# The last expert's rows are put to their tokens by matmuls with zeros and ones, and the other experts' sum is loaded back beside it

### What is the reference?

```python
def ffn(hidden_states, gate_w, Wg, Wu, Wd, Sg, Su, Sd):   # E = 16, C = 256
    scores = softmax(flat_x @ gate_w.T).T
    topk_weight, topk_idx = top_k(scores, C)
    xg = flat_x[topk_idx]
    g = einsum('ecd,eid->eci', xg, Wg)
    u = einsum('ecd,eid->eci', xg, Wu)
    h = gelu(g) * u
    eo = einsum('eci,edi->ecd', h, Wd) * topk_weight[..., None]
    flat_out = zeros_like(flat_x).at[topk_idx.reshape(-1)].add(eo.reshape(-1, d))
    shared = gelu(hidden_states @ Sg.T) * (hidden_states @ Su.T) @ Sd.T
    return flat_out + shared

x = layernorm(x + ffn(x, ...))
```

### What was edited?

The last expert's rows no longer go through the scatter. While that expert's hidden tiles are made, VectorE compares a row of numbers 0 to 2047, made by GpSimd, with the token numbers of the expert's 256 rows, which gives a matrix of zeros and ones (`last_spread`). The reload of `acc` waits for the first fifteen experts only and comes in two halves. The last expert's down matmuls put each half of the rows into a PSUM tensor of its own; ScalarE scales a half into a high part and VectorE makes the low part. Then 64 matmuls with `last_spread` put the rows to their tokens, VectorE adds each pair of token tiles to the reloaded rows and takes their statistics, GpSimd makes two more values for each group, and ScalarE normalises. Apart from this, in cross-attention the rows of ones of the later query blocks are waited for block by block, and a small copy of the last expert's token numbers stands ahead of the copy of all.

```diff
@@ -1085,7 +1084,7 @@
                     for n in range(1, NB):
                         sp.wait_ge(parts_out[n], 32)
                     for n in range(1, NB):
-                        stack_ones(sp, s, s.q_later[n][:, :, :], ones_in)
+                        stack_ones(sp, s, s.q_later[n][:, :, :], stacked[n])
                 if 1 <= it < NB:
                     stack_queries(sp, s, it, s.q_later[it][:, :, :], slice(0, PAIRS), stacked[it])
             sp.wait_ge(rows_in, 16 * G * NIT)
@@ -1203,10 +1202,8 @@
                 if kind == "chunk" and what == 2 * NCH:
                     pe.wait_ge(k_stacked, 16 * K_STACK_DMAS)
                     pe.wait_ge(stacked[0], 16 * (2 * len(Q_PARTS) + 2))
-                if kind == "chunk" and what == NG * NCH:
-                    pe.wait_ge(ones_in, 32 * (NB - 1))
                 if kind == "chunk" and what and what % (NG * NCH) == 0:
-                    pe.wait_ge(stacked[what // (NG * NCH)], 16 * 2 * len(Q_PARTS))
+                    pe.wait_ge(stacked[what // (NG * NCH)], 16 * (2 * len(Q_PARTS) + 2))
                 buffer_free(entry)
                 if kind == "chunk":
                     max_chunk(what)
@@ -1609,7 +1606,8 @@
         w_parts_at = [{n: sb(f"w_parts{p}_{n}", [P, 2, WORDS], F32R) for n in WEIGHTS} for p in (1, 0)][::-1]
         all_stats = sb("all_stats3", [P, NT, 6])
         mvs = sb("mvs3", [P, NT, 2])
-        scale = sb("scale3", [P, 2, NT])
+        scale = sb("scale3", [P, 3, NT])
+        last_token = sb("last_token", [P, CT])
         x_ps = ps("xg_ps", [P, KD, CAP])
         gu_ps = [ps(f"gu_ps{i}", [P, 2, CAP]) for i in range(4)]
         d_ps = [ps(f"d_ps{i}", [P, CT, D]) for i in range(2)]
@@ -1678,13 +1676,20 @@
         tick = sem("tick")
         added = sem("added")
         rows_out_free = sem("rows_out_free")
-        back = [sem(f"rows_back{i}") for i in range(NB)]
+        back = [sem(f"rows_back{i}") for i in range(2)]
         step = sem("n3_step")
         norm_step = sem("n3_norm_step")
         var_ready = sem("var_ready3")
         scale_ready = sem("scale_ready3")
         normed = sem("normed")
         stored = sem("stored")
+        spread_made = sem("last_spread_made")
+        sum_ready, sum_taken = sem("last_sum_ready"), sem("last_sum_taken")
+        LAST = E - 1
+        column = s.w_raw["gate"][:, 0:T].bitcast(I32)
+        last_spread = w_parts_at[0]["gate"]
+        last_rows = xgT[:, 0, :, :, :]
+        SPREAD_PIECES = 4
         rows = lambda ap: ap.rearrange("(t p) d -> p t d", p=P)
 
         def split_pieces(e, p, first, last, split):
@@ -1703,9 +1708,10 @@
                 for n, name in enumerate(WEIGHTS):
                     sp.wait_ge(w_low, W_ALL * (e - 1) + W_PIECES * (n + 1))
                     load_weight(sp, s, name, e)
-            sp.wait_ge(added, 16 * CT * E)
-            for n in range(NB):
-                sp.dma_start(s.act[:, QT * n:QT * (n + 1), :], rows(s.acc)[:, QT * n:QT * (n + 1), :]).then_inc(back[n], 16)
+            sp.wait_ge(added, 16 * CT * LAST)
+            for n in range(2):
+                half = slice(NT // 2 * n, NT // 2 * (n + 1))
+                sp.dma_start(s.act[:, half, :], rows(s.acc)[:, half, :]).then_inc(back[n], 16)
             for n in range(NB):
                 sp.wait_ge(normed, QT * (n + 1))
                 sp.dma_start(rows(s.out)[:, QT * n:QT * (n + 1), :], s.act[:, QT * n:QT * (n + 1), :]).then_inc(stored, 16)
@@ -1792,13 +1798,16 @@
             with pool.Fori(2, E // 2) as pair:
                 for p in range(2):
                     expert(pair, p)
+            pool.wait_ge(w_low, W_ALL * LAST + W_PIECES)
+            pool.iota(column, pattern=[[1, T]], base=0, channel_multiplier=0).then_inc(const_step, 1)
             scatter(E - 2, 0, 2 * E - 2)
-            scatter(E - 1, 1, 2 * E - 1)
             link = chain(pool, norm_step)
             for n in range(NB):
                 part = slice(QT * n, QT * (n + 1))
                 pool.wait_ge(var_ready, n + 1)
-                norm_scale(pool, link, norm_consts(s, QT), mvs[:, part, 1], scale[:, 0, part], scale[:, 1, part]).then_inc(scale_ready, 1)
+                link(norm_scale(pool, link, norm_consts(s, QT), mvs[:, part, 1], scale[:, 0, part], scale[:, 1, part]))
+                link(pool.tensor_tensor(scale[:, 2, part], mvs[:, part, 0], scale[:, 1, part], ALU.mult))
+                pool.tensor_scalar(scale[:, 2, part], scale[:, 2, part], -1.0, None, ALU.mult).then_inc(scale_ready, 1)
 
         def shared_piece(pe, kind, at, part):
             if kind == "gate_up":
@@ -1868,10 +1877,38 @@
                                       start=(i == 0), stop=(i == FT - 1))
                 mm.then_inc(d_ready, 1)
 
+            def down_last():
+                pe.wait_ge(w_low, W_ALL * E)
+                for c in range(CT):
+                    pe.wait_ge(out_ready, LAST + 1 + c)
+                    for i in range(FT):
+                        if c == 0:
+                            pe.wait_ge(h_low, FT * LAST + i + 3)
+                        mm = products(pe, d_ps[1 - c][:, c, :], both(lambda a: hidden[:, a, i, c * P:(c + 1) * P]),
+                                      both(lambda a: w_parts_at[1]["down"][:, a, i * D:(i + 1) * D]),
+                                      start=(i == 0), stop=(i == FT - 1))
+                    mm.then_inc(d_ready, 1)
+
+            def add_last():
+
+                pe.wait_ge(h_ready, FT * E + 4)
+                pe.wait_ge(spread_made, SPREAD_PIECES)
+                pe.wait_ge(x_low, E + 1 + CT)
+                for t in range(NT):
+                    if t >= 8 and t % 2 == 0:
+                        pe.wait_ge(sum_taken, t // 2 - 3)
+                    for n, (a, c) in enumerate(((0, 0), (0, 1), (1, 0), (1, 1))):
+                        mm = pe.matmul(gu_ps[t // 2 % 4][:, t % 2, :], last_spread[:, c, t * P:(t + 1) * P], last_rows[:, a, c, :],
+                                       start=(n == 0), stop=(n == 3))
+                    if t % 2:
+                        mm.then_inc(sum_ready, 1)
+
             def expert(pair, p, last=False):
                 gate_up(pair, p)
-                if not last:
-                    turn_rows(pair + p, 1 - p)
+                if last:
+                    down_last()
+                    return
+                turn_rows(pair + p, 1 - p)
                 down(pair, p)
 
             pe.wait_ge(s.x2T_taken, NT // 2)
@@ -1935,6 +1972,7 @@
                     expert(pair, p)
             expert(E // 2 - 1, 0)
             expert(E // 2 - 1, 1, last=True)
+            add_last()
 
         def on_scalar(act):
             def split_rows(e, p):
@@ -2002,6 +2040,15 @@
                     expert(pair, p)
             expert(E // 2 - 1, 0)
             expert(E // 2 - 1, 1, last=True)
+            for c in range(CT):
+                act.wait_ge(d_ready, E + 1 + c)
+                act.activation(last_rows[:, 0, c, :], d_ps[1 - c][:, c, :], ACT.Identity,
+                               scale=xg[:, 1, c, D + LAST:D + E]).then_inc(x_high, 1)
+            for t in range(NT):
+                if t % QT == 0:
+                    act.wait_ge(scale_ready, t // QT + 1)
+                act.activation(s.act[:, t, :], s.act[:, t, :], ACT.Identity, bias=scale[:, 2, t:t + 1],
+                               scale=scale[:, 1, t:t + 1]).then_inc(normed, 1)
 
         def on_vector(dve):
             dve.sem_inc(h_ready, 4)
@@ -2031,6 +2078,15 @@
                     ins = dve.tensor_scalar(rows_out[:, p, c, :], d_ps[p][:, c, :],
                                             xg[:, p, c, ds(e + D, 1)], None, ALU.mult)
                 ins.then_inc(out_ready, 1)
+
+            def spread_last(n):
+                c, half = divmod(n, 2)
+                cols = slice(half * T // 2, (half + 1) * T // 2)
+                if n == 0:
+                    dve.wait_ge(gu_ready, FT * LAST)
+                    dve.wait_ge(const_step, CONST_STEPS + 1)
+                dve.tensor_scalar(last_spread[:, c, cols], column[:, cols], last_token[:, c:c + 1], None,
+                                  ALU.is_equal).then_inc(spread_made, 1)
 
             def expert(pair, p, last=False):
                 e = 2 * pair + p
@@ -2045,10 +2101,13 @@
                     if not last:
                         split_pieces(e + 1, 1 - p, n, n + WITH_TILE[i], split)
                         n += WITH_TILE[i]
+                    elif 1 <= i <= SPREAD_PIECES:
+                        spread_last(i - 1)
                 low(e, FT - 1)
-                if not last:
-                    split_rows(e + 1, 1 - p)
-                    split_pieces(e + 1, 1 - p, n, W_ALL, split)
+                if last:
+                    return
+                split_rows(e + 1, 1 - p)
+                split_pieces(e + 1, 1 - p, n, W_ALL, split)
                 scale_rows(pair, p)
 
             link = chain(dve, r_step)
@@ -2133,6 +2192,7 @@
             dve.wait_ge(listed, 1)
```

(41 more changed lines are left out.)

### What does the profiler show before the change?

One profiled execution on the slowest core, in us unless ns is written; L12 is line 12 of the kernel. 1 busy time (PEld: TensorE's weight loads), 2 busy tenths in 40 slices (PEclk: granted clock), 3 DMA queues, 4 the chain that ended last, 5 costly groups with the idle time before them and its releaser, 6 DMA issues.

```text
span 1360.2 us, 25825 instructions
## 1 busy us (share of the span) xinstructions
PE 1264.6 (93%) x9870; PEld 839.5 (62%) x9870; DVE 1034.1 (76%) x1696; ACT 869.8 (64%) x1665; POOL 289.9 (21%) x431
## 2 busy tenths in 40 slices
PE   7899989989899999999999999997898999999990
PEld 4688868875344444444444444444356999999990
DVE  4487757775789999999999999635744888888873
ACT  2376655652478888888888888763124766677650
POOL 0324424342200200000000000013243233333323
PEclk9899999998789999999999999999999999999995
DMA  8540002007214310000000000104013666666634
GB/s 292 145 54 1 1 1 56 1 6 98 94 22 63 49 19 2 2 2 2 2 2 2 1 2 1 48 16 144 1 33 139 211 213 207 197 202 200 212 86 131
DMA packets 40721, 100.71 MB, mean 74 GB/s; under 512 B 7736, under 2 KB 23924, under 8 KB 34356
## 3 DMA queue, kind: packets, MB, share of 16 engines
q1 hardware_dynamic: 33964, 88.10, 21.6%
q0 software_dynamic: 6144, 8.65, 3.6%
q10 hardware_dynamic: 520, 2.67, 1.6%
HBM read 81.03 MB, written 18.12 MB: 73 GB/s over the span
## 4 chain that ended last, share of the span: by engine, by line
PE 84%; DVE 6%; ACT 5%; DMA 2%; issue 1%; POOL 1%; SPq 0%; DVEq 0%; ACTq 0%; POOLq 0%
PE o_ps L1233 17%; PE gu_ps L89 13%; PE e_ps L1248 10%; PE a_ps L1171 10%; PE d_ps L89 7%; PE scores L89 6%; PE y L89 4%; PE gu_ps L1809 3%; PE turned L659 2%; PE pj L89 2%; PE d_ps L1818 1%; PE e_ps L1145 1%; ACT xprobs L1322 1%; ACT probs L754 1%; PE pj L251 1%
## 5 line engine op out<-in xcount | busy, mean ns | idle before, releaser
L1334 DVE TENSOR_REDUCE chunk_max<-a_ps 128x2 f32<-128x800 f32 (+1 forms) x512 | 481.6, 988 | 64.1 <-PE a_ps L1171 57.8
L1322 ACT ACTIVATE xprobs<-e_ps 128x512 f32<-128x512 f32 (+1 forms) x832 | 451.4, 596 | 107.2 <-PE e_ps L1248 102.2
L1233 PE MATMUL o_ps<-xprobs,cv 128*32 128x256 f32 (+1 forms) x3328 | 270.0, 397 | 4.7 <-ACT xout_sb L1310 4.0
L1171 PE MATMUL a_ps<-k_stack,q_stack 50*128 50x400 f32 (+1 forms) x768 | 157.6, 397 | 0.0
L1248 PE MATMUL e_ps<-q_stack,k_stack 52*128 52x512 f32 (+1 forms) x624 | 144.4, 445 | 0.5 <-DMA q_stack<-max_rows 0.5
L1233 PEld LDWEIGHTS o_ps<-xprobs,cv 128*32 128x32 f32 (+1 forms) x3328 | 66.0, 108 | 123.2 <-issue 68.6
L1171 PEld LDWEIGHTS a_ps<-k_stack,q_stack 50*128 50x128 f32 x768 | 73.2, 184 | 80.2 <-issue 33.8
L89 PE MATMUL gu_ps<-xgT,w_parts_gate 128*128 128x256 f32 x768 | 113.8, 284 | 4.6 <-DVE e_product L2041 3.6
L89 PE MATMUL gu_ps<-xgT,w_parts_up 128*128 128x256 f32 x768 | 114.0, 285 | 0.0
L1111 POOL CAST max_part<-neg_max 128x16 fp32r<-128x16 f32 x16 | 3.1, 197 | 496.6 <-DVE neg_max L1342 496.6
L1248 PEld LDWEIGHTS e_ps<-q_stack,k_stack 52*128 52x128 f32 (+1 forms) x624 | 69.2, 180 | 58.6 <-ACT xprobs L1322 44.2
(11 more groups left out here) (262 smaller groups left out, 1825.3 us busy)
## 6 DMA issues: line engine op xcount, KB each, us to landing
w_raw_gate<-in_wg SPq DMA_DIRECT2D x16, 1024.0 KB, 5.2
w_raw_up<-in_wu SPq DMA_DIRECT2D x16, 1024.0 KB, 4.8
w_raw_down<-in_wd SPq DMA_DIRECT2D x16, 1024.0 KB, 4.9
q_stack<-q_parts SPq DMA_DIRECT2D x18, 256.0 KB, 9.8
k_parts<-cv SPq DMA_DIRECT2D x2, 1602.0 KB
q_parts<-q_part SPq DMA_DIRECT2D x6, 512.0 KB, 3.4
k_stack<-k_parts SPq DMA_DIRECT2D x6, 400.5 KB
k_stack<-k_parts ACTq DMA_DIRECT2D x6, 400.5 KB
```

Source lines behind the costliest of these rows:

```text
L1171: mm = pe.matmul(a_ps[place["chunk", c] % 2][:, BLK * ab:BLK * ab + b - a], queries(s, n, p)[rows, qt * P:(qt + 1) * P], s.k_stack[p // 4] ...
L1233: mm = pe.matmul(o_ps[VW * h:VW * (h + 1), at], s.cv[0:rows, j, G * g + h, :], probs[0:rows, (it * STEPS + j) % 2, h, at], start=(j == 0 a ...
L1322: act.activation(probs[0:rows, (it * STEPS + j) % 2, h, :], e_ps[at % 3][0:rows, :], ACT.Exp).then_inc(exp_done, 1)
L1334: dve.tensor_reduce(chunk_max[:, it % 2, 2 * pair:2 * pair + 2, qt, quarter], a_ps[at % 2][:, :].rearrange("p (a n) -> p a n", a=2)[:, :, ...
```

### How fast was the old version?

| | |
|---|---|
| median of 3 runs | 1362.68 us (1361.68 to 1364.41) |
| profiled execution, its own time | 1362.21 us |
| its span | 1360.2 us |
| PE, VectorE, ScalarE, GpSimd busy | 93%, 76%, 64%, 21% of the span |
| a gelu tile, 128x256 (ScalarE) | 383 ns |
| a product tile, 128x256 (VectorE) | 420 ns |
| spacing of the last expert's hidden tiles | 1.44 us |
| VectorE's work in one of them | two instructions of 0.42 us |
| spacing of GpSimd's small steps in the last norm | 0.28 us |
| granted clock, 1320 to 1330, and 1340 to 1361 | 1.00 and 0.50 of full speed |

### What did the forecast say?

The prediction saw no throughput bound where the change acts, only a serial chain behind the last down matmuls: 7.3 us saved, 0.8 given back, 1362.7 - 6.5 = 1356.2 us. It predicted 1356.3 us, range 1353.5 to 1360.0.

### Did it help?

New time over old: 0.9949, so faster.

The changed kernel takes 1356.77 us (median of 16 runs, 1347.62 to 1361.72) against 1363.8 for the kernel before, timed beside it (16 runs). The ratio is 0.9949, with a 95% interval from 0.9931 to 0.9967: 4.5 to 9.4 us faster. The profiled span is 1354.4 us against 1360.2.

What follows compares the result with a forecast made beforehand.

Steps and rivals of the forecast that it cites:

- the last store: End of the kernel: the last store's 4.1 us, from 1356.12 to the end of the span, was to stay.
- The old chain: Behind the last expert's down matmuls: one serial chain of 22.6 us to the last variance; the new one 15.3, 7.3 less.
- The reload hidden by the matmuls: Other experts' last scatter issued at 1315.97, reload starting near 1320, both halves in by about 1331, behind the matmuls.
- The 3.74: Landing time in us forecast for the other experts' last scatter, ahead of the reload, "as before".
- The comparisons in the last expert's gaps: Four 128x1024 comparisons making zeros and ones, estimated 1.1 us each, fit where VectorE is busy 0.84 of each tile's 1.44.
- VectorE's 1.68 us for each pair of token tiles: New tail: addition 0.69, two statistics 0.70, two aggregates 0.19, gaps 0.1; 13.4 us for eight pairs.
- The feared 2.7 us a pair: Strongest way to no gain: VectorE's dependent work costs 2.7 a pair, giving 8 us back, 1364 us; same 0.08, slower 0.05.
- The sum: Whole tail: 7.3 us less on the chain, 0.8 given back; 1362.7 - 6.5 = 1356.2 us.
- Two smaller terms: Before the first addition: scaling 0.4, low part 0.42, gaps 0.1, first matmuls 1.0 us; at the end: four ScalarE rows of 0.4.

### Why was the prediction right, and where its sum was off?

The main cause: the last expert's scatter and the reload of all rows left the serial chain at the end of the kernel. From the end of the last expert's down matmuls to VectorE's first work on the reloaded rows it took 11.8 us before (1329.23 to 1341.05) and takes 2.5 after (1328.87 to 1331.33), 9.4 less. Of these, 7.5 are left at the last variance, because VectorE's work up to it, now with the additions and without the normalising, takes 12.6 us instead of 10.8; 5.7 are left where the last normalising starts, because the last group waits 1.4 for GpSimd and has two steps more; 5.0 where it ends, with ScalarE's 2.07 us instead of VectorE's 1.38; and 5.4 at the end of the span (31.0 us before, 25.5 after).

With the matmuls and the early reload alone, VectorE normalising as before, these 31.0 us became 25.9; with only the normalising moved to ScalarE, 32.5. With everything in place but the reload held until the down matmuls had ended, 28.4. So the reload beside the matmuls gives 2.9 us, and the rest of the change the other 2.5, of which 2.1, by difference, are the matmuls with zeros and ones in place of the scatter and 0.4 lie at the last store. Who normalises is worth nothing up to the end of the normalising: 22.0 us after the matmuls on VectorE, 21.9 on ScalarE.

Point by point:

- *The old chain.* The prediction read 22.6 us from the matmuls' end to the last variance: scaling, scatter, landing and reload up to the first statistics, then four groups of statistics shared with the normalising. After the change the last variance comes 15.1 us after the matmuls, 7.5 less; 7.3 were forecast.
- *The reload hidden by the matmuls.* It was forecast to be in by about 1331; the halves landed near 1327 and 1330, and the first addition, at 1331.33, waited for PE. The scatter ahead of it landed later than forecast (issued at 1315.64, the reload only at 1321.23, 5.6 us later instead of 3.74), but the first half still had about 4 us to spare. The 3.74 was that of the last expert's scatter; the very scatter in question, the fifteenth expert's second, had taken 4.7 in the trace of the kernel before.
- *The comparisons in the last expert's gaps.* They took 0.75 to 0.77 us each instead of 1.1. The last expert's down matmuls began 11.5 us behind its first gate matmuls in both traces (1311.79 to 1323.31 before, 1311.43 to 1322.95 after), so they cost nothing.
- *VectorE's 1.68 us for each pair of token tiles.* The mechanism held, the size was too large: additions start 1.52 us apart (1333.84, 1335.36, 1336.88), and from the first addition to the last variance it is 12.6 us and not 13.4. The feared 2.7 us a pair did not come.
- *The step that failed, inside a right forecast, is who sets the end.* The sum let the last group's GpSimd steps follow the last variance at once. But a group is nine dependent steps, 3.27 us, against 3.04 for two pairs on VectorE, and the four groups run back to back from 1335.53, so the last starts 1.4 us after its variance. With five of the nine steps left out the normalising ended 2.7 us earlier, twice the 1.3 to 1.4 by which one group was shortened; VectorE was then what the last group waited for.
- *Two smaller terms.* The way to the first addition took 2.5 us and not 1.9 (scaling and low part 0.48 and 0.50, and the first pair of matmuls 1.3). ScalarE's four normalising rows took 2.07 us instead of 1.6: they were sized from the gelu tile of 0.38, which has no bias or scale per partition. With a scale per partition the scaling of a half took 0.47 in the same trace; with both, the normalising row has a mean of 588 ns, and the rows start 0.49 apart. The Trainium skill, page "ScalarE: Activation LUTs", section "What ACT_TABLE_LOAD costs", has 186 ns plus 0.833 ns an element for an instruction whose scale and bias are fixed numbers, about 93 ns more for each of the two that is a column with one value per partition, and an overlap of about 93 ns between neighbours. By that page a row of 256 with two such columns takes an estimated 585 ns, 492 apart, which this trace bears out; the gelu tile would take 399, and the trace has 383.

The misses partly cancel, so that the forecast came this close is in part luck. As time against the sum they are +0.5 to the first addition, -0.8 on VectorE, +1.4 in GpSimd's queue, +0.5 on ScalarE's rows, -0.5 at the last store (3.6 us and not 4.1, for a reason that no run shows), together 1.1 us. The trace of the tail gives 5.4 us of gain where 6.5 were forecast, and the 1356.77 us measured lie beside the 1356.3 predicted. The timed difference, 4.5 to 9.4 us by its interval, holds 5.4. Against the kernel before as timed beside the experiments (1362.47, 31 runs) it is 5.7; whether any of the further part up to 7.0, its value against 1363.8, is more than scatter between runs can't be told from these runs.

VectorE normalising less does not help by itself. In the kernel before, GpSimd waited at most 0.4 us between one group and the next (1342.95 to 1354.70); with only the normalising moved, its two more steps a group, at 0.28 each, let the last normalising start 1.5 us later, although VectorE had its last variance 3.8 us sooner.

The small edit in cross-attention shows no gain either. The last expert's down matmuls end at 1328.87, 1330.58, 1329.26 and 1330.12 in the four traces with it, and at 1329.23 and 1329.18 in the two without.

### What carries over to other kernels?

At the end of a kernel, read the chain of waits and ask which of its links need the last piece of work at all: here fifteen sixteenths of the experts' sum could be loaded while the last piece was still being computed, and an indirect accumulate plus a round trip through memory became 8 us of matmuls, of which only the first pair, 1.3 us, stood ahead of the additions. When a long wait is taken out, size every queue behind it as a rate and not only the last item: per group, GpSimd needed 3.27 us and VectorE 3.04, and the slower of the two decides. Moving work off an engine paid nothing here: it can pay only if that engine is the one that the last item waits for, and the extra steps land on whoever receives them.

### What did the runs show of the hardware that was not expected?

- A dependent GpSimd step on 128x4 values costs 0.28 us (0.20 busy and 0.07 to the next), but the step that raises to a power 1.05 us, as much as four others; nine steps make the 3.27 us that set the end.
- VectorE's comparison of 128x1024 against a column took 0.75 us, hardly more than an addition of 128x512 from PSUM (0.66 to 0.69).
- The landing of an indirect accumulate of 128 rows was not steady: in the kernel before, 3.7 us from its issue for the last expert's second and 4.7 for the fifteenth's; in the changed kernel the fifteenth's second took 5.6. No run shows why.
